# Attention scores as four groups of 32 feature rows on four PSUM banks

## What was changed

The scores of a unit become 16 matmuls: for each half `f` and chunk `c`, four groups `r` of 32 feature rows (two heads), each on a bank of its own. The queries lie in `q_pair`, two heads side by side, so a matmul has 32 rows, 64 output partitions and 128 columns. The scores of a whole unit are made at once, and VectorE copies them out in two instructions, each over two banks. The masked scores move from `shared` to a tile of their own with two buffers of a unit each. Intra parts have one bank (4) instead of two, token sums one (5). The order within a unit is written anew on TensorE and VectorE, and the two half transposes of slot 0 come directly before `to_tokens`.

```diff
@@ -20,6 +20,8 @@
 C = 64
 NC = P // C
 HH = HEADS // NF
+ROW_TILES = 4
+PAIR_COLS = 2 * C
 SLOTS = 2
 PAIRS = B // SLOTS
 UNITS = SLOTS * T
@@ -88,7 +90,8 @@
         k_prod = sb("k_prod", [P, 2, 2, D])
         qT = sb("qT", [P, SLOTS, NF, S])
         kT = sb("kT", [P, SLOTS, NF, S])
-        q_wide = sb("q_wide", [P, SLOTS, NF, HH, S])
+        q_pair = sb("q_pair", [P, SLOTS, NF, 2, S])
+        sT = sb("sT", [P, 2, ROW_TILES, NF * PAIR_COLS])
         u_exact = sb("u_exact", [P, NF, S])
         bias_h = u_exact[0:BIAS_ROWS].rearrange("p f n -> p (f n)")[:, 0:BLOCKS * D // 2].bitcast(BF16).rearrange(
             "p (b d) -> p b d", b=BLOCKS)
@@ -113,7 +116,6 @@
 
         shared = before("shared", [P, 4 * NF * S])
         state = shared[:, 0:2 * NF * S].rearrange("p (s r f n) -> p s r f n", s=SLOTS, r=4, f=NF)
-        sT = shared[:, 2 * NF * S:3 * NF * S].rearrange("p (b h n) -> p b h n", b=2, h=HH)
         u_hi, u_lo = sb("u_hi", [P, NF, S], F32R), sb("u_lo", [P, NF, S], F32R)
 
         hT = [sb(f"h{s}", [P, NF, S]) for s in range(SLOTS - 1, -1, -1)][::-1]
@@ -125,7 +127,9 @@
         la = shared[:, LAYERS * NF * D:(LAYERS * NF + 2) * D].rearrange("p (j o) -> p j o", j=2)
         lbt = shared[:, (LAYERS * NF + 2) * D:(LAYERS * NF + 4) * D].rearrange("p (j o) -> p j o", j=2)
 
-        bank = [es.enter_context(nc.psum_tensor(f"bank{i}", [P, 512], F32)) for i in range(8)]
+        score_banks = es.enter_context(nc.psum_tensor("score_banks", [P, ROW_TILES, 512], F32))
+        bank = [score_banks[:, i] for i in range(ROW_TILES)]
+        bank += [es.enter_context(nc.psum_tensor(f"bank{i}", [P, 512], F32)) for i in range(ROW_TILES, 8)]
 
         const_in, vec_in, gate_in = sem("const_in"), sem("vec_in"), sem("gate_in")
         tab_in = [sem(f"tab_in{i}") for i in range(T // 2)]
@@ -184,7 +188,7 @@
                 sp.wait_ge(t_ev, 2 * UNITS * p + 2 * T * (s + 1))
                 for h in range(HH):
                     rows = slice(h * HD, (h + 1) * HD)
-                    sp.dma_start(q_wide[rows, s, :, h, :], qT[rows, s]).then_inc(wide_in[s], 16)
+                    sp.dma_start(q_pair[rows, s, :, h % 2, :], qT[rows, s]).then_inc(wide_in[s], 16)
 
             def pair(p, more):
                 if more:
@@ -306,7 +310,7 @@
 
             pool.memset(minus_half[:, :], -0.5).then_inc(half_set, 1)
             pool.memset(ones[:, :], 1.0).then_inc(ones_set, 1)
-            pool.memset(q_wide[:, 0].rearrange("p f h s -> p (f h s)"), 0.0).then_inc(wide_zero, 1)
+            pool.memset(q_pair[:, 0].rearrange("p f h s -> p (f h s)"), 0.0).then_inc(wide_zero, 1)
             for s in range(SLOTS):
                 for t in range(T):
                     pool.wait_ge(tab_in[t // 2], 16)
@@ -318,7 +322,7 @@
             for s in range(SLOTS):
                 gate_rows(0, s)
             bias_less_row(1)
-            pool.memset(q_wide[:, 1].rearrange("p f h s -> p (f h s)"), 0.0).then_inc(wide_zero, 1)
+            pool.memset(q_pair[:, 1].rearrange("p f h s -> p (f h s)"), 0.0).then_inc(wide_zero, 1)
             for b in range(BLOCKS):
 
                 pool.wait_ge(w2_round, b + 1)
@@ -352,11 +356,11 @@
                 return bank[2 * s + d][:, i * D:(i + 1) * D]
 
             def evacuate_intra(p, u):
-                act.wait_ge(intra_ps, 2 * UNITS * p + 2 * u + 2)
+                act.wait_ge(intra_ps, UNITS * p + u + 1)
                 if u >= 2:
 
                     act.wait_ge(tok_ps, UNITS * p + u - 1)
-                act.activation(intra[:, u % 2].rearrange("p g n -> p (g n)"), bank[2 + u % 2][:, 0:256],
+                act.activation(intra[:, u % 2].rearrange("p g n -> p (g n)"), bank[4][:, 0:256],
                                ACT.Copy).then_inc(intra_ev, 1)
 
             def spread_values(p, s, chunks=range(NC)):
@@ -561,13 +565,17 @@
                     dve.wait_ge(y1_ps, ((BLOCKS * p + blk) * SLOTS + s) * 2 + d + 1)
                     statistics(p, ln_event(blk + 1, s, d), lambda s, d, i: bank[2 * s + d][:, i * D:(i + 1) * D])
 
-            def evacuate_scores(p, i):
-
-                dve.wait_ge(score_ps, 2 * UNITS * p + i + 1)
-                if i >= 2:
-                    dve.wait_ge(intra_ps, 2 * UNITS * p + i - 1)
-                dve.tensor_tensor(sT[:, i % 2], bank[i % 2][:, :].rearrange("p (h n) -> p h n", h=HH),
-                                  causal.unsqueeze(1).broadcast_to([P, HH, C]), ALU.mult).then_inc(score_ev, 1)
+            def evacuate_scores(p, u, half):
+
+                two = slice(2 * half, 2 * half + 2)
+                groups = NF * PAIR_COLS // C
+                dve.wait_ge(score_ps, UNITS * p + u + 1)
+                if u >= 2:
+                    dve.wait_ge(intra_ps, UNITS * p + u - 1)
+                dve.tensor_tensor(sT[:, u % 2, two].rearrange("p r (g n) -> p r g n", n=C),
+                                  score_banks[:, two, 0:groups * C].rearrange("p r (g n) -> p r g n", n=C),
+                                  causal.unsqueeze(1).unsqueeze(1).broadcast_to([P, 2, groups, C]),
+                                  ALU.mult).then_inc(score_ev, 1)
 
             def evacuate_state(p, s, k):
 
@@ -587,7 +595,7 @@
             def residual_x1(p, u):
                 s, t = u // T, u % T
                 dve.wait_ge(tok_ps, UNITS * p + u + 1)
-                dve.scalar_tensor_tensor(x1[:, s, t, :], bank[4 + u % 2][:, 0:256], row_gate[:, s, t:t + 1],
+                dve.scalar_tensor_tensor(x1[:, s, t, :], bank[5][:, 0:256], row_gate[:, s, t:t + 1],
                                          x[:, s, t, :], ALU.mult, ALU.add).then_inc(x1_ready, 1)
 
             def evacuate_h(p):
@@ -620,18 +628,18 @@
             def pair(p, more):
 
                 dve.wait_ge(rg_ready, SLOTS * (p + 1))
-                for i in range(2 * UNITS):
-                    u, f = i // 2, i % 2
-                    evacuate_scores(p, i)
-                    if i >= 1 and (i - 1) % (NC * T) < NC * T - 1:
-                        evacuate_state(p, (i - 1) // (NC * T), (i - 1) % (NC * T))
-                    if f == 1 and u >= 1:
-                        residual_x1(p, u - 1)
-                        x1_statistics(p, u - 1)
+                for half in range(2):
+                    evacuate_scores(p, 0, half)
+                for u in range(UNITS):
+                    for c in range(NC):
+                        if u % T < T - 1 or c == 0:
+                            evacuate_state(p, u // T, NC * (u % T) + c)
+                        if u + 1 < UNITS:
+                            evacuate_scores(p, u + 1, c)
+                    residual_x1(p, u)
+                    x1_statistics(p, u)
                 if more:
                     x_statistics(p + 1, 0, 0)
-                residual_x1(p, UNITS - 1)
-                x1_statistics(p, UNITS - 1)
                 y1_statistics(p, 0, 0)
                 evacuate_h(p)
                 if more:
@@ -691,21 +699,24 @@
                         last = pe.transpose(dst[:, col:col + P], src[:, f * P:(f + 1) * P], ident)
                 last.then_inc(t_ps, 1)
 
-            def scores(p, i):
-                u, f = i // 2, i % 2
+            def scores(p, u):
                 s, t = u // T, u % T
-                if u % T == 0 and f == 0:
+                if u % T == 0:
 
                     pe.wait_ge(wide_in[s], 16 * HH * (p + 1))
                     pe.wait_ge(t_ev, 2 * UNITS * (p + 1))
                     pe.wait_ge(v_ready, NC * (SLOTS * p + s + 1))
                     pe.wait_ge(ctx_in[s], 16 * (p + 1))
-                if i >= 2:
-                    pe.wait_ge(score_ev, 2 * UNITS * p + i - 1)
-                for c in range(NC):
-                    cols = slice(t * P + c * C, t * P + (c + 1) * C)
-                    last = pe.matmul(bank[i % 2][c * C:(c + 1) * C, :], kT[:, s, f, cols], q_wide[:, s, f, :, cols],
-                                     start=True, stop=True)
+                if u >= 1:
+                    pe.wait_ge(score_ev, 2 * UNITS * p + 2 * u)
+                for f in range(NF):
+                    for c in range(NC):
+                        cols = slice(t * P + c * C, t * P + (c + 1) * C)
+                        for r in range(ROW_TILES):
+                            rows = slice(PAIR_W * r, PAIR_W * (r + 1))
+                            last = pe.matmul(bank[r][c * C:(c + 1) * C, f * PAIR_COLS:(f + 1) * PAIR_COLS],
+                                             kT[rows, s, f, cols], q_pair[rows, s, f, :, cols], start=True, stop=True,
+                                             skip_group_check=True)
                 last.then_inc(score_ps, 1)
 
             def update_state(p, s, k):
@@ -717,6 +728,8 @@
                 elif s == 0:
 
                     pe.wait_ge(t_ev, 2 * UNITS * (p + 1))
+                    if p >= 1:
+                        pe.wait_ge(o_ev, 2 * SLOTS * p)
                 for f in range(NF):
                     for j in range(P // PAIR_W):
 
@@ -728,30 +741,30 @@
```

(53 more changed lines are left out.)

## The computation

```python
def retention_forward(Q, K, V):          # Q = layernorm(x), K = V = ctx
    q = _xpos(split(Q, HEAD), downscale=False)
    k = _xpos(split(K, HEAD), downscale=True)
    v = split(V, HEAD)
    D = _decay_mask(S, _gammas(HEADS).astype(Q.dtype))
    scores = jnp.einsum('bhsd,bhtd->bhst', q, k) * D[None]
    out = jnp.einsum('bhst,bhtd->bhsd', scores, v)
    return out.transpose(0, 2, 1, 3).reshape(B, S, HEADS * HEAD)
...
x = x + jnp.tanh(g_xattn[0]) * retention
x = x + jnp.tanh(g_ffn[0]) * ffn(_layernorm(x, axis=-1))   # 3 blocks: linear, layernorm, gelu, linear, residual
```

## Where the time went without the edit

| what | value |
| --- | --- |
| time, median of 3 runs (lowest, highest) | 438.77 us (437.62, 438.85) |
| the profiled execution: its time, its span | 438.43 us, 436.6 us |
| granted TensorE clock, mean | 0.996 of full speed |
| TensorE matmuls busy | 379.2 us (87%) |
| VectorE busy | 308.9 us (71%) |
| ScalarE busy | 211.9 us (49%) |
| GpSimd busy | 236.7 us (54%) |
| chain of waits that ended last | PE 49%, DVE 29%, POOL 11% |

### One profiled run, no edit

How to read it: one execution, slowest core, us unless ns; L and a number is a source line. 1 busy time by engine, 2 the same in 40 slices (tenths; PEclk the granted TensorE clock), 3 DMA queues, 4 the chain that set the end, 5 groups by cost and what they waited for, 6 DMA issues and landing times.

```text
span 436.6 us, 10293 instructions
## 1 busy us (share of the span) xinstructions
PE 379.2 (87%) x4152; PEld 268.1 (61%) x4152; DVE 308.9 (71%) x827; ACT 211.9 (49%) x391; POOL 236.7 (54%) x289
## 2 busy tenths in 40 slices
PE   0342899898998999998998999989998999999994
PEld 0232356676777556666777566767776565777772
DVE  1799576698956766698856766789776756656764
ACT  4447113276777313267777303377677203356552
POOL 6799502668789103578789004578888000233530
PEclk9999999999999999999999999999999999999998
DMA  8961303030030323020030502110030600000002
GB/s 255 360 136 46 50 3 100 2 99 0 0 50 0 69 80 99 5 95 1 2 48 0 141 9 98 37 62 1 2 49 2 146 3 3 3 0 2 0 2 96
DMA packets 17373, 23.51 MB, mean 54 GB/s; under 512 B 1837, under 2 KB 14253, under 8 KB 16942
## 3 DMA queue, kind: packets, MB, share of 16 engines
q1 hardware_dynamic: 16592, 22.03, 18.6%
q10 hardware_dynamic: 734, 0.83, 0.8%
HBM read 14.46 MB, written 4.19 MB: 43 GB/s over the span
## 4 chain that ended last, share of the span: by engine, by line
PE 49%; DVE 29%; POOL 11%; issue 4%; DMA 3%; ACT 3%; SPq 0%; DVEq 0%; ACTq 0%; POOLq 0%
PE bank L707 13%; PE bank L765 6%; PE bank L761 6%; PE bank L741 5%; POOL rs L264 5%; DVE st L540 5%; POOL u_lo L273 5%; PE bank L816 4%; PE bank L808 4%; DMA tab<-in_tables 3%; PE bank L853 3%; PE bank L834 3%; DVE h L609 3%; DVE minus_mean L501 2%; DVE ve L550 2%
## 5 line engine op out<-in xcount | busy, mean ns | idle before, releaser
L264 POOL TENSOR_TENSOR rs<-ve,minus_half 128x2 f32<-128x2 f32 x64 | 53.7, 840 | 156.5 <-DVE nm L551 154.1
L707 PE MATMUL bank<-q_wide,kT 128*64 128x512 f32 x256 | 74.4, 629 | 7.4 <-DVE w L671 7.4
L345 ACT ACTIVATE zn<-bank,nb,rs 128x256 f32<-128x256 f32 x96 | 49.0, 561 | 43.0 <-POOL nb L267 43.0
L359 ACT ACTIVATE u_exact<-bank 128x256 f32<-128x256 f32 x32 | 12.3, 384 | 100.4 <-PE bank L741 100.4
L540 DVE BATCH_NORM_STATS2 st<-bank 128x6 f32<-128x256 f32 x96 | 36.4, 422 | 28.2 <-PE bank L816 28.1
L808 PE MATMUL bank<-w,h 128*128 128x256 f32 x192 | 56.3, 380 | 0.0
L569 DVE TENSOR_TENSOR shared<-bank,const 128x512 f32<-128x512 f32 x64 | 44.0, 687 | 16.7 <-PE bank L707 16.4
L816 PE MATMUL bank<-w,h 128*128 128x256 f32 x192 | 53.9, 379 | 0.0
L741 PEld LDWEIGHTS bank<-shared,v_chunk 128*32 128x32 f32 x1024 | 17.4, 110 | 53.7 <-DVE shared L569 29.2
L232 POOL TENSOR_TENSOR k_prod<-ctx,tab 128x512 f32<-128x512 f32 x32 | 41.6, 1300 | 15.0 <-DMA ctx<-in_ctx 15.0
L377 ACT ACTIVATE u_hi<-bank,vec 128x512 fp32r<-128x512 f32 x48 | 34.8, 774 | 18.2 <-PE bank L834 18.2
(11 more groups left out here) (75 smaller groups left out, 786.1 us busy)
## 6 DMA issues: line engine op xcount, KB each, us to landing
x<-in_x SPq DMA_DIRECT2D x8, 512.0 KB, 3.6
ctx<-in_ctx SPq DMA_DIRECT2D x8, 512.0 KB, 4.8
q_wide<-qT SPq DMA_DIRECT2D x64, 64.0 KB, 2.4
out<-zn SPq DMA_DIRECT2D x8, 512.0 KB, 4.6
tab<-in_tables SPq DMA_DIRECT2D x2, 1024.0 KB, 11.1
shared<-in_scales SPq DMA_DIRECT2D x2, 768.0 KB
x<-in_qweights SPq DMA_DIRECT2D x1, 1024.0 KB, 14.6
zn<-in_qweights SPq DMA_DIRECT2D x1, 512.0 KB, 14.0
```

What stands on the lines that cost most here:

```text
L264: pool.tensor_tensor(rs[:, s, d], ve[:, s, d], minus_half[:, 0:2], ALU.pow).then_inc(ln_rs, 1)
L345: act.activation(zn[:, s, 2 * d + i, :], src(s, d, i), ACT.Identity, bias=nb[:, s, d, i:i + 1], scale=rs[:, s, d, i:i + 1]).then_inc(zn_re ...
L707: last = pe.matmul(bank[i % 2][c * C:(c + 1) * C, :], kT[:, s, f, cols], q_wide[:, s, f, :, cols], start=True, stop=True)
```

## A guess before measuring

TensorE was taken to bound the attention stage. Slots of 16.4 us against about 18, less part given back, save 1.8 us per pair; 0.6 is lost after: about 5 us in all, so 433.5 us, range 425 to 444.

## Timing with the edit

New time over old: 1.011, so slower.

The changed kernel takes 443.08 us (median of 5 runs, 441.25 to 445.05) against 438.1 us before: ratio 1.011, 95% interval 1.0089 to 1.0131. It is slower by about 1.1%. The profiled execution took 444.51 us, its span is 442.7 us, and the granted TensorE clock averages 0.973 of full speed against 0.996.

A forecast was written before the change was run, and what follows sets the result against it.

The forecast's parts named there:

- The price of the scores: Attention stage, TensorE: 32 score records at the state update's 16 ns each take 0.5 us, shedding about 1.6 us per unit.
- The loop through both engines: Attention units: TensorE and VectorE in series, VectorE idle about 1.1 us; 4.1 (even) to 4.7 us (odd), 2.8 for a slot's last.
- About 1.5 us at the seventh unit, and something at the eighth: Stage end: token products wait for ScalarE's 0.60 us copy of slot 0's transposes, then its intra copy, giving back this time.
- The pairs taken as alike: Attention stages: one saving, 1.8 us per pair, reckoned for every pair, with statistics of 0.4 to 1.0 us per unit.
- 0.6 lost after it: After the attention stage: the next pair's statistics move behind the last residual, costing 0.6 us per pair.
- row groups don't overlap: Scores in the loop: 32 records take 1.2 us or more, each exposed, giving 446 us; strongest way to slower (slower 0.25).

## Looking back

### Why the prediction came out on the wrong side

Forecast were 433.5 us, about 5 us faster; measured were 443.08 us, 5 us slower.

The main cause of the slowdown: in the new order TensorE waits, from the sixth unit of a stage on, for a state copy of VectorE, in the first three of the four pairs VectorE is held up there beside GpSimd's preparation of the next pair's keys, and from about the end of that wait TensorE runs at half its clock. With the key preparation left out, the changed kernel took 435.05 us and the kernel before 434.78 us: the same time. So 4.3 of the 5 us are what the new order adds to the cost of that preparation, 8.0 us against 3.7. The other half of the cause is why the kernel isn't faster: what the smaller scores won was given back at the end of every stage, most of it by the place of two transposes directly before the token products (the matmuls that put the results in token order). With these moved to the start of their units the kernel took 429.79 us.

Step by step:

- **The price of the scores: right in size, with luck in the reason.** 32 small records were put at 0.5 us, by taking the state update's 16 ns per record for theirs; the trace has 0.45 us of issue, and TensorE's score time fell from 17.6 to 6.2 us per pair, 1.4 us per unit where 1.6 were forecast. But the records pass in rounds: the scores' eight at a time, a round of 128 columns every 0.11 us, the state update's four at a time, a round of 32 columns every 0.03 us. That both come to 14 to 16 ns per record is chance.
- **The loop through both engines: right.** Units of 4.1 and 4.7 us with VectorE idle 1.1 us in each were forecast; 4.08, 4.71 and 1.12 us were measured. The last unit of the first sequence took 3.26 us where 2.8 were forecast. With the scores issued ahead of the second state update the units of the undisturbed fourth pair took 3.48 and 4.09 us.
- **"About 1.5 us at the seventh unit, and something at the eighth": mis-sized.** In the fourth pair the new order leads by 3.81 us at the sixth residual (26.29 us after the stage's start against 30.10) and gives 3.34 us of it back. The first part is as forecast: the seventh residual came 6.33 us after the sixth, 1.6 over a normal 4.7. The eighth unit was put at nothing in the sum, and it wasn't nothing. Moving the transposes alone won 2.08 us in that stage, 1.61 at the seventh unit and 0.46 at the eighth. The other 1.3 us is the order itself: the old one made the last two units' token products back to back, so its eighth residual came 1.45 us after the seventh, where the new one takes 4.10 us. So the fourth stage gained 0.47 us in place of 1.8, which is 5.3 us over four pairs.
- **The pairs taken as alike: this step failed.** The sum was made with one stage, times four, at full clock and with VectorE's usual times. Pairs 1 to 3 were 1.30, 3.74 and 2.83 us worse than the fourth by comparison with before, 7.9 us together. Only in these pairs does GpSimd prepare keys. Two small statistics of VectorE took 1.05 and 0.62 us in the second pair instead of 0.16 and 0.17, each ending with a GpSimd operation. The old trace already showed 0.56 and 0.62 us at this place, but TensorE had its own queue of scores and token products then, and was busy for 5.71 of the 6 us from 172 to 178 us. In the new order the statistics stand in the loop, TensorE waited 2.61 us instead of the fourth pair's 1.28, and then the granted clock was 0.5 for some 6.8 us. The clock is the larger part of it: from the sixth residual to the seventh the second pair took 3.73 us more than the fourth, 1.33 by the longer wait and 2.40 by what followed it at half the clock. The experiment agrees: sixteen idle transposes in that wait kept the clock at 1.0 there and shortened these three stages by 2.2 to 2.8 us, of which faster statistics can explain 0.9 us in all.
- **"0.6 lost after it": wrong.** The stretch between the stages is 59.1 us in both kernels, so nothing was lost there; over four pairs that is 2.4 us better than forecast.

The last three steps add up: 5.3 and 7.9 us worse and 2.4 us better are 10.8 us, and that is the distance from the forecast gain of 4.8 us to the 6.0 us that the stages of the two traces differ by.

The rival named, that row groups don't overlap, at 446 us, lies near the measured time but is not what happened: the 32 records were issued in 0.45 us, not in 1.2. Its figure does not follow from its own terms either: 0.7 us more in each of the 28 units whose scores stand in the loop would be 19.6 us on top of 433.5, some 453 us.

The slow statistics agree with the Trainium skill, "SBUF — State Buffer", section "SBUF: two separate sides": VectorE and GpSimd share a pair of ports which one of them holds for a whole instruction while the other fully blocks, for VectorE operations with two inputs in SBUF (against a GpSimd operation that reads SBUF) or in a mode that uses both ports. The trace agrees in the times: the first statistic has two inputs in SBUF, took 1.05 us and ended 0.02 us after a GpSimd multiplication; the second has one, took 0.62 us and ended 0.03 us after a GpSimd addition. In which mode the second ran no run here shows.

The fall of the clock agrees with the Trainium skill, "TensorE: Matmul & The Clock Gate", section "What's actually happening": "the default state is throttled, and activity releases the throttle." Here the level went from 1.0 to 0.5 at the end of a stretch of 2.61 us with no matmul, and stayed at 1.0 when that stretch was filled.

What stays open is why the clock falls at some waits and not at others. In the changed kernel it fell at a wait of 1.97 us in the first pair; with the transposes moved it did not fall at one of 2.01 us in the second. With the scores issued first it also fell at an early unit of the second pair, and with both the transposes moved and the keys left out it still fell once, at 143 to 147 us, with no wait over 0.8 us ahead of it in that stage.

### What to carry to other kernels

When a change takes work off the busiest engine, write down the new loop and ask which engine's small operations now stand in it, and what slows those: the key preparation that cost 3.7 us beside a busy TensorE cost 8.0 us here once the loop went through the engine that it slows. Where a stage repeats, read more than one repetition, since the fourth pair alone, without GpSimd's work, would have shown a gain. And before giving up a faster step, look at the order around it: with two transposes placed earlier the same kernel took 429.79 us, 1.9% less than before the change.

### What the runs showed of the hardware

With 11.4 us of matmul time per pair taken off TensorE and waits in their place, its granted clock was lower: mean 0.973 against 0.996; with the same small scores and the key preparation left out it was 0.995 in the profiled execution. Filling a wait with matmuls that nobody reads made the kernel 4.2 us faster (443.08 to 438.91 us). And small matmuls that lie on different parts of the array start within 0.05 us of each other, in rounds, and of the three forms in this kernel those with more columns have the longer rounds: four records on tiles of 128 x 32 with 32 columns every 0.03 us, four such with 64 columns every 0.06 us, eight records on tiles of 32 x 64 with 128 columns every 0.11 us.
